# First weights and input of a transformer layer loaded as one piece from two DMA queues

**Trace summary.** One profiled execution on the slowest core, in us unless ns is written; L12 is line 12 of the kernel. 1 busy time (PEld: TensorE's weight loads), 2 busy tenths in 40 slices (PEclk: granted clock), 3 DMA queues, 4 the chain that ended last, 5 costly groups with the idle time before them and its releaser, 6 DMA issues.

```text
span 82.2 us, 1742 instructions; the slowest of 8 cores (81.0 to 82.2 us)
## 1 busy us (share of the span) xinstructions
PE 75.5 (92%) x589; PEld 66.7 (81%) x589; DVE 50.5 (61%) x181; ACT 43.6 (53%) x148; POOL 40.6 (49%) x78
## 2 busy tenths in 40 slices
PE   4994999999999999999999999999999999999900
PEld 4993899996978969889797975989877899999800
DVE  3410764747838867878696996424445387993660
ACT  3201454785898796987989896310306127332000
POOL 5051698070499275191613418962089999100220
PEclk9999999999999999999999999999999999999996
DMA  0899999899972974029050700071000000000011
GB/s 0 280 185 267 307 279 324 319 340 285 259 293 21 309 242 145 0 35 372 13 155 0 263 0 0 0 211 52 0 0 0 0 0 0 0 0 4 8 64 64
DMA packets 3755, 10.47 MB, mean 127 GB/s; under 512 B 417, under 2 KB 674, under 8 KB 3746
## 3 DMA queue, kind: packets, MB, share of 16 engines
q1 hardware_dynamic: 3744, 10.36, 41.0%
q10 hardware_dynamic: 2, 0.00, 0.0%
HBM read 10.09 MB, written 0.26 MB: 126 GB/s over the span
## 4 chain that ended last, share of the span: by engine, by line
PE 81%; DMA 8%; DVE 3%; issue 2%; POOLq 1%; POOL 1%; ACT 1%; SPq 0%
DMA xw<-xw_dram 8%; PE t_ps L341 8%; PE o_ps L356 6%; PE b_ps L366 6%; PE q_ps L271 6%; PE q_ps L272 5%; PE q_ps L273 5%; PE s_ps L330 4%; PE s_ps L271 4%; PE s_ps L272 3%; PE s_ps L273 3%; PE o_ps L271 2%; PE a_ps L287 2%; PE b_ps L297 2%; PE o_ps L273 2%
## 5 line engine op out<-in xcount | busy, mean ns | idle before, releaser
L884 POOL TENSOR_SCALAR prob<-prob,rrow 128x128 f32<-128x128 f32 (+1 forms) x32 | 13.1, 426 | 19.0 <-DVE rrow L700 18.9
L554 ACT ACTIVATE prob<-prob,nmax 128x128 f32<-128x128 f32 (+1 forms) x32 | 14.2, 446 | 3.9 <-DVE nmax L693 3.9
L693 DVE CUSTOM_DVE_ANT_0 prob<-s_ps,mask 128x128 f32<-128x128 f32 (+1 forms) x32 | 9.8, 354 | 1.8 <-PE s_ps L273 1.8
L872 POOL TENSOR_TENSOR ff_lo<-ff_raw,ff_hi 128x512 fp32r<-128x512 f32 x7 | 9.0, 1289 | 0.6
L903 POOL TENSOR_TENSOR rstd<-vareps,mhalf 128x1 f32<-128x1 f32 x4 | 2.2, 550 | 12.7 <-DVE vareps L724 12.7
L271 PE MATMUL q_ps<-xt_hi,a_hi 128*128 128x256 f32 x28 | 8.0, 285 | 0.1
L272 PE MATMUL q_ps<-xt_lo,a_hi 128*128 128x256 f32 x28 | 7.9, 282 | 0.0
L273 PE MATMUL q_ps<-xt_hi,a_lo 128*128 128x256 f32 x28 | 7.9, 281 | 0.0
L341 PE MATMUL t_ps<-ident,prob 128*128 128x128 f32 x48 | 7.0, 282 | 0.0
L341 PEld LDWEIGHTS t_ps<-ident,prob 128*128 128x128 f32 x48 | 5.1, 140 | 1.6 <-issue 1.6
L330 PE MATMUL s_ps<-kt,q 128*128 128x128 f32 x32 | 6.2, 275 | 0.0
(11 more groups left out here) (191 smaller groups left out, 232.9 us busy)
## 6 DMA issues: line engine op xcount, KB each, us to landing
wa_raw<-wa_dram SPq DMA_DIRECT2D x8, 448.0 KB, 8.1
ff_raw<-wff_dram SPq DMA_DIRECT2D x6, 512.0 KB, 4.9
wb_raw<-wb_dram SPq DMA_DIRECT2D x8, 320.0 KB, 4.5
xw<-xw_dram SPq DMA_DIRECT2D x1, 384.0 KB, 6.6
x_tok<-x_dram SPq DMA_DIRECT2D x1, 256.0 KB, 5.5
out_dram<-y SPq DMA_DIRECT2D x2, 128.0 KB, 1.7
line<-line_dram ACTq DMA_DIRECT2D x1, 0.8 KB
```

The costliest lines, as they stand in the source:

```text
L554: last = nc.scalar.activation(prob[:, i, h, cols], prob[:, i, h, cols], ACT.Exp, bias=nmax[:, i, h, t:t + 1], scale=-1.0, accum_out=rowsum ...
L693: last = nc.vector.tensor_tensor_reduce(out=prob[:, i, h, cols], in0=s_ps[h][:, cols], in1=mask[:, (1 - t) * P:2 * P], scale=-SCALE, scala ...
L872: return nc.gpsimd.tensor_tensor(to, of, high.bitcast(F32), ALU.subtract)
L884: last = nc.gpsimd.tensor_scalar(prob[:, i, h, cols], prob[:, i, h, cols], rrow[:, i, h, t:t + 1], 1.0, ALU.mult, ALU.mult)
```

**Timings so far.**

| | before |
|---|---|
| median of 3 runs | 83.82 us (83.31 to 84.14) |
| profiled execution, its own time | 84.07 us |
| its span, slowest core | 82.2 us |
| spans of the 8 cores | 81.0 to 82.2 us |
| TensorE busy | 75.5 us, 92% |
| VectorE, ScalarE, GpSimd busy | 50.5, 43.6, 40.6 us |
| large-transfer queue | 10.36 MB, 41.0% of 16 DMA engines |
| chain that ended last: TensorE, DMA, VectorE | 81%, 8%, 3% |

**Computes.**

```python
q = (x @ Wq.T)                                  # 16 heads of 128 (nope) + 64 (rope)
ckv = x @ Wkva.T                                # 64 latent + 64 rope key
kv = rms_norm(ckv[..., :64], w) @ Wkvb.T        # per head 128 key (nope) + 128 value
# rope by cos/sin on q_pe and k_pe; k_full = [k_nope, k_pe shared by the heads]
scores = einsum('bhqd,bhkd->bhqk', q_full, k_full) * 192 ** -0.5   # causal
out = softmax(scores) @ v, then @ Wo.T
x = layernorm(x + out)
x = layernorm(x + (silu(x @ w_gate.T) * (x @ w_up.T)) @ w_down.T)
```

**Modification.**

`wa[0]` and `xw` become one piece `first` of 6,656 bytes per partition (832 KB), laid in one tile `early` behind the slots of pairs 1 to 3. SyncE's queue brings its partitions 0 to 63 and ScalarE's queue its partitions 64 to 127, each as its queue's first large transfer (ScalarE issues it after `line`); both add 16 to one semaphore, and every reader waits for 32. The slots are renumbered so that pair 0 has the last one. TensorE runs two warming matmuls before the fold in place of three before and two after it, and `ckv` follows the fold with no wait of its own. The split of input chunk 1 moves from GpSimd to ScalarE (high) and VectorE (low).

```diff
+        early = sb("early", [P, A_SLOTS * WA + XW])
+        wa_raw = early[:, 0:A_SLOTS * WA].rearrange("p (s w) -> p s w", s=A_SLOTS)
+        xw = early[:, A_SLOTS * WA:A_SLOTS * WA + XW]
...
+        wa_loaded = [first_loaded] + [sem(f"wa{s}_loaded") for s in range(1, NP)]
+        def slot(s):
+            return (s - 1) % A_SLOTS
...
-            load_a(0)
-            sp.dma_start(xw[:, :], xw_in).then_inc(xw_loaded, 16)
+            sp.dma_start(early[0:P // 2, (A_SLOTS - 1) * WA:], first_in[0:P // 2, :]).then_inc(first_loaded, 16)
             for s in range(1, A_SLOTS):
                 load_a(s)
...
             def fold_a(s):
-                pe.wait_ge(wa_loaded[s], 16)
+                pe.wait_ge(wa_loaded[s], 32 if s == 0 else 16)
...
-            keep_busy(3, t_ps[0])
+            keep_busy(2, t_ps[0])
             fold_a(0)
-            keep_busy(2, t_ps[0])
-            pe.wait_ge(xw_loaded, 16)
...
             act.dma_start(line[:, :], line_in).then_inc(line_loaded, 16)
-            act.wait_ge(xw_loaded, 16)
-            copy(xt_hi[:, 0, :], xt[:, 0, :]).then_inc(xt_hi_ready[0], 1)
+            act.dma_start(early[P // 2:P, (A_SLOTS - 1) * WA:], first_in[P // 2:P, :]).then_inc(first_loaded, 16)
+            act.wait_ge(first_loaded, 32)
+            for c in range(NC):
+                copy(xt_hi[:, c, :], xt[:, c, :]).then_inc(xt_hi_ready[c], 1)
             fold_hi(0)
...
-            dve.wait_ge(xt_hi_ready[0], 1)
-            low(xt_lo[:, 0, :], xt[:, 0, :], xt_hi[:, 0, :]).then_inc(xt_lo_ready[0], 1)
+            for c in range(NC):
+                dve.wait_ge(xt_hi_ready[c], 1)
+                low(xt_lo[:, c, :], xt[:, c, :], xt_hi[:, c, :]).then_inc(xt_lo_ready[c], 1)
             fold_lo(0)
...
             rope_parts(0)
-            pool.wait_ge(xw_loaded, 16)
-            keep(xt_hi[:, 1, :], xt[:, 1, :]).then_inc(xt_hi_ready[1], 1)
-            pool.wait_ge(xt_hi_ready[1], 1)
-            low(xt_lo[:, 1, :], xt[:, 1, :], xt_hi[:, 1, :]).then_inc(xt_lo_ready[1], 1)
```

More of the change, by code:

```diff
@@ L56, with layer @@
 WB_O, WB = 2 * LORA, 2 * LORA + 2 * HID
-def layer(nc, xw_in, x_in, line_in, wa, wb, wff, out):
+def layer(nc, first_in, x_in, line_in, wa, wb, wff, out):
     with ExitStack() as ctx:
@@ L81, in layer @@
         mhalf = sb("mhalf", [P, 2])
-        wa_raw = sb("wa_raw", [P, A_SLOTS, WA])
+        early = sb("early", [P, A_SLOTS * WA + XW])
+        wa_raw = early[:, 0:A_SLOTS * WA].rearrange("p (s w) -> p s w", s=A_SLOTS)
+        xw = early[:, A_SLOTS * WA:A_SLOTS * WA + XW]
         wb_raw = sb("wb_raw", [P, B_SLOTS, WB])
@@ L88, in layer @@
         ff_hi, ff_lo = (sb(f"ff_{n}", [P, NL + ND, WF], F32R) for n in ("hi", "lo"))
-        xw = sb("xw", [P, XW])
         xt = xw[:, 0:NC * S].rearrange("p (c s) -> p c s", c=NC)
@@ L133, in layer @@
         ht_ps = out_ps
-        line_loaded, xw_loaded, x_loaded = (sem(f"{n}_loaded") for n in ("line", "xw", "x"))
-        wa_loaded = [sem(f"wa{s}_loaded") for s in range(NP)]
+        line_loaded, first_loaded, x_loaded = (sem(f"{n}_loaded") for n in ("line", "first", "x"))
+        wa_loaded = [first_loaded] + [sem(f"wa{s}_loaded") for s in range(1, NP)]
         wb_loaded = [sem(f"wb{s}_loaded") for s in range(NP)]
@@ L191, in rope_of_raw @@
         def rope_of_raw(s):
-            return wa_raw[:, s % A_SLOTS, WA_PE:WA].rearrange("p (c h d) -> p c h d", c=NC, h=2)
+            return wa_raw[:, slot(s), WA_PE:WA].rearrange("p (c h d) -> p c h d", c=NC, h=2)
         def gu_of(parts, g, c, j):
@@ L225, in load_a @@
                     sp.wait_ge(pe_lo_ready, s - A_SLOTS + 1)
-                sp.dma_start(wa_raw[:, s % A_SLOTS, :], wa[s]).then_inc(wa_loaded[s], 16)
+                sp.dma_start(wa_raw[:, slot(s), :], wa[s - 1]).then_inc(wa_loaded[s], 16)
             def load_b(s):
@@ L287, in fold_a @@
                         last = nc.tensor.matmul(fold_bank(s)[:, at:at + LORA],
-                                                wa_raw[:, s % A_SLOTS, h * HID + c * P:h * HID + (c + 1) * P],
-                                                wa_raw[:, s % A_SLOTS, WA_K + h * LORA:WA_K + (h + 1) * LORA],
+                                                wa_raw[:, slot(s), h * HID + c * P:h * HID + (c + 1) * P],
+                                                wa_raw[:, slot(s), WA_K + h * LORA:WA_K + (h + 1) * LORA],
                                                 start=True, stop=True)
@@ L293, in fold_turned @@
             def fold_turned(s):
-                pe.wait_ge(wa_loaded[s], 16)
+                pe.wait_ge(wa_loaded[s], 32 if s == 0 else 16)
                 for h in range(2):
                     last = nc.tensor.matmul(b_ps[h * LORA:(h + 1) * LORA, HID:2 * HID],
-                                            wa_raw[:, s % A_SLOTS, WA_K + h * LORA:WA_K + (h + 1) * LORA],
-                                            wa_raw[:, s % A_SLOTS, h * HID:(h + 1) * HID], start=True, stop=True)
+                                            wa_raw[:, slot(s), WA_K + h * LORA:WA_K + (h + 1) * LORA],
+                                            wa_raw[:, slot(s), h * HID:(h + 1) * HID], start=True, stop=True)
                 last.then_inc(at_done, 1)
@@ L874, in rope_parts @@
             def rope_parts(s):
-                pool.wait_ge(wa_loaded[s], 16)
+                pool.wait_ge(wa_loaded[s], 32 if s == 0 else 16)
                 keep(a_rope(a_hi, s), rope_of_raw(s)).then_inc(pe_hi_ready, 1)
@@ L971 @@
                            np.asarray(L0_attn_kv_a_norm_weight).reshape(1, LORA)], axis=1)
-    shared = {"line": line, "wa": wa, "wb": wb, "wff": np.concatenate([gu, dn], axis=0)}
+    shared = {"line": line, "wa": wa[1:], "wb": wb, "wff": np.concatenate([gu, dn], axis=0)}
     cores = []
     for b in range(N_CORES):
-        own = {"xw": np.concatenate([xs[b].reshape(S, NC, P).transpose(2, 1, 0).reshape(P, NC * S), wkvat], axis=1),
+        own = {"first": np.concatenate([wa[0], xs[b].reshape(S, NC, P).transpose(2, 1, 0).reshape(P, NC * S), wkvat], axis=1),
                "x": xs[b].reshape(NT, P, HID).transpose(1, 0, 2)}
```

**After the run.** Run time went up by 5.2%.

| | before | after |
|---|---|---|
| median | 83.86 us (83.31 to 84.14, 4 runs) | 88.28 us (87.9 to 88.45, 4 runs) |
| profiled execution, its span | 84.07, 82.2 us | 88.26, 86.5 us |
| spans of the 8 cores | 81.0 to 82.2 us | 83.8 to 86.5 us |
| large transfers landed, mean of the cores | 7.09 us (6.40 to 7.81) | 7.97 us (7.29 to 8.89) |
| first query matmul, mean | 8.38 us | 11.14 us |

The kernel became slower: ratio 1.052, 95% interval 1.045 to 1.059, or 4.4 us. (Landing is the start of ScalarE's first cast of `xt`, which waits for the load alone.) On the slowest cores of the two profiles the first key transpose moved from 12.35 to 16.64 us, 4.29 us, and the span by 4.3 us. So everything was lost before that transpose, and nothing afterwards.

What follows compares the result with a forecast made beforehand. The prediction took the kernel's start as bound by the wait for `xw`, then TensorE: landing 1.05 us earlier, less 0.75 us of work moved onto the path, gains 0.3 us, from 83.82 to 83.5 us, range 82.5 to 84.7.

Steps and rivals of the forecast that it cites:

- the first queries set the end: Near the start: what moves the first query matmul (9.07 us) should move the end by about as much.
- joining puts the fold and its casts on the path: Between landing and queries: fold and two copies in a row, about 2.0 us against 1.28, so about 0.75 us added.
- the fold and the `ckv` matmuls would keep the durations: After the landing: fold priced at 1.18 us, L418 at 1.16 us fitting behind it under the two copies.
- the piece would land at 6.75 us: Landing of both halves: estimated at 6.75 us, between 5.8 and 7.8, which is 1.05 us earlier than 7.79.
- break-even: Landing of both halves: the change pays only if it is under 7.79 - 0.75, about 7.05 us.
- the limit is either the queue or the slowest engine: Landing: two queues start the second half without waiting; if the slowest DMA engine sets it, it stays near 7.8 us.
- SyncE's next loads would take a share from ScalarE's half: Start of the loads: SyncE's loads for the next pairs follow its half at once and take a share; no size given.
- The way to the other side: Slowest DMA engine sets the landing near 7.8 us, 0.75 us lost in full, 84.6 us; slower by over 1%: 0.19.

**Why the prediction was wrong.**

The main cause of the slowdown is TensorE's clock. Joining moved the fold (the eight matmuls on the first pair's weights) behind the landing of the whole piece and left two warming matmuls (which only keep TensorE busy) instead of five. So TensorE stood idle for 2.27 to 4.00 us ahead of the landing, where before the longest wait was 1.2. The granted clock fell from 1.00 to 0.50 (2.4 to 1.2 GHz) on seven of eight cores; the eighth ran at half rate with no fall on record. On the slowest core the fold, the `ckv` matmuls and most of the first queries, until about 14.7 us, ran at half rate. With 24 warming matmuls in that wait and nothing else altered, the kernel took 85.77 instead of 88.28 us, and its ratio to before fell from 1.052 to 1.018. That is 2.5 us by the times and about 2.8 by the ratios, of the 4.4 us. The rest, about 1.9 us on the slowest core, is a landing 1.0 us later and the fold on the path, 0.87.

The page "TensorE: Matmul & The Clock Gate" of the Trainium skill (Part 1) gives these two levels as the clock's idle and busy states and says that being throttled is the default, which activity releases. The records here agree, with 1.00 and 0.50.

The forecast was 83.5 us, in a range of 82.5 to 84.7. Step by step:

- That the first queries set the end, so that a shift there passes on: right. The first key transpose moved by 4.29 us on the slowest core, the span by 4.3.
- That joining puts the fold and its casts on the path, for about 0.75 us: right in size. At full clock the queries begin 2.13 us after the landing (both halves in one queue, 14 warming matmuls), before 1.29 (both are means of the cores); the difference is 0.84.
- That the fold and the `ckv` matmuls would keep the durations that the rows of before show (1.18 and 1.16 us): this step failed, and it is the main error. Those rows were taken at full clock, with the fold and the warming matmuls in the wait. On the slowest core they took 1.97 and 2.02 us, and with the queries behind them this cost 2.4 us. The change was priced for the place that the fold moves to; what it leaves behind was not asked.
- That the piece would land at 6.75 us, about a us earlier: wrong in sign, and the second step that failed. On the slowest core it landed at 8.87, before 7.79; by the means of the cores at 7.97, before 7.09. So it came about a us later, 2.1 us behind the forecast. The 7.79 was the latest of the eight cores; by the means, break-even lay near 7.09 - 0.75 = 6.3 us.
- That the limit is either the queue or the slowest engine: incomplete. The missing term is the shape. Two halves of 64 partitions in one queue landed at 7.88 us at 219 GB/s between 3 and 5 us; one transfer of all 128, with the same 14 warming matmuls, at 6.41 and 318 GB/s. The second queue changes little (7.97) and saves nothing.
- That SyncE's next loads would take a share from ScalarE's half: right in kind. Holding them back brought the landing from 7.97 to 7.28 us. Where each half covers all 128 partitions, and SyncE's is done in 3.4 to 3.9 us, the share is large and ScalarE's half lands at 9.24.
- The way to the other side, a landing unmoved near 7.8 and 84.6 us, had the right direction, a landing about a us too early for the slowest core, and lacked the clock. With the clock held by 24 warming matmuls the kernel took 85.8 us, about 84.6 and that us.

Splitting was thus the wrong half of the idea, and one transfer of 128 partitions the good one: it landed the same bytes 0.7 us earlier (6.41 against 7.09) than the two loads of before did. Split in halves on two queues but not joined, the loads landed at 8.07 us, and the kernel took 86.74 us (ratio 1.029). The one transfer, with 14 warming matmuls, still ended at a ratio of 1.008 (1.004 to 1.013), since the fold on the path (0.84 us) and warming matmuls that outlasted the landing (the fold began at 7.03, the piece was there at 6.41) used this up.

The page "DMA: Bandwidth & Descriptors" of the Trainium skill (Rules for kernel authors) says of two transfers to disjoint partition halves "Don't bother", as both use the same 16 DMA engines, and advises one transfer of 128 partitions; the runs agree with the advice, and add that the halves are a loss, of 1.47 us in landing (7.88 against 6.41). The page "SBUF — State Buffer" of the Trainium skill (Door 1: The DMA port swizzle) says that partitions 0 to 63 reach only 8 of the 16 ports, and 64 to 127 the other 8. That could explain the low rate of halves in one queue (219 GB/s); but the two halves on two queues, in flight together, moved hardly more (229, in another execution 247), and no run shows which ports a transfer used. Why a transfer over 64 partitions is slow stays open.

**What to carry to other kernels.**

Before work is moved out of a wait ahead of a critical stretch of matmuls, ask what keeps TensorE's clock up in that wait; if the change empties it, fill it with warming matmuls up to the landing, and price the warming that outlasts it. Load what is wanted first as one transfer over all 128 partitions at the head of one queue: a half in a second queue competes with everything that the first queue issues next, and is done last. Compare a landing like with like, mean of the cores with mean or slowest core with slowest, since the cores of one execution differed by 1.4 us in the kernel before (6.40 to 7.81).

**What the runs showed of the hardware.**

- The length of a wait alone did not decide whether the clock fell. With the piece cut by columns (half of the bytes of all 128 partitions on each queue), 14 warming matmuls had ended at 6.64 us on core 5, and after 2.33 us without a matmul it ran at half rate (1.97 and 2.02 us for fold and `ckv`); core 3 of the same execution waited 2.91 us and kept the full rate. Waits of about 1.2 us in the kernel before did not cost it. But with the two loads of before split in halves on two queues, core 6 waited 1.05 us, and the clock went to 0.50 during the `ckv` matmuls (in the stretches of one us, the last three columns are the granted clock, the DMA share and GB/s):

```profile
6.35 0.48 PE L278 MATMUL t_ps<-warm 128*128 128x256 f32 x2
7.88 1.51 PE L418 MATMUL t_ps<-xw 128*128 128x128 f32 x8 [1.05 <-DMA xw<-xw_dram]
...
7.00:8.00 1.00, 0.12 (x1) 0.12 (x2) 0.00 (x0) 0.14 (x1) 0.09 (x1) 1.00 0.96 293
8.00:9.00 1.00, 1.00 (x8) 1.00 (x8) 0.69 (x2) 0.55 (x2) 0.92 (x2) 0.76 1.05 301
9.00:10.00 1.00, 1.00 (x6) 0.98 (x6) 0.09 (x2) 0.57 (x5) 0.32 (x1) 0.50 0.87 290
```

With both halves in one queue, core 5 waited 1.89 us and kept the full rate.
- A granted clock of 1.00 in the first 20 us is no proof of full rate: on core 2 of the changed kernel it read 1.00 while 256-column matmuls followed each other every 0.21 us instead of 0.12. The durations have to be read too.
- In all three kernels with the piece as one transfer, each pair of neighbouring cores (0 and 1, 2 and 3, 4 and 5, 6 and 7) had one core that landed at 5.4 to 5.9 us and one that landed at 6.5 to 8.1 (for cores 0 and 1: 5.71 and 6.98, 5.94 and 7.21, 5.39 and 6.91 us). What the two of a pair share was not tested.
